# A transformer block with adaptive norms: bias loads, filler products, late norms and the turn back of the sums rearranged

**Profile.** How to read it: one execution, slowest core, us unless ns; L and a number is a source line. 1 busy time by engine, 2 the same in 40 slices (tenths; PEclk the granted TensorE clock), 3 DMA queues, 4 the chain that set the end, 5 groups by cost and what they waited for, 6 DMA issues and landing times. The chain is left out here.

```text
span 454.2 us, 9977 instructions
## 1 busy us (share of the span) xinstructions
PE 428.2 (94%) x3686; PEld 177.0 (39%) x3686; DVE 401.5 (88%) x536; ACT 357.1 (79%) x556; POOL 142.6 (31%) x311
## 2 busy tenths in 40 slices
PE   8798999999999999999999999999999996999795
PEld 8444322222222222222222222222254564766583
DVE  5768999999999999999999999999965699687695
ACT  1754788989989899898998989999877774466773
POOL 5933686222343112221121211212125336700000
PEclk9959999999999999999999999999999998999999
DMA  7233002112021131221212112020000053305321
GB/s 204 30 45 55 3 12 34 24 23 37 13 36 23 26 38 26 36 35 25 35 27 37 23 24 36 15 37 6 6 7 6 7 176 124 107 12 210 108 93 46
DMA packets 22794, 21.21 MB, mean 47 GB/s; under 512 B 8332, under 2 KB 17610, under 8 KB 22746
## 3 DMA queue, kind: packets, MB, share of 16 engines
q1 hardware_dynamic: 19658, 19.43, 20.8%
q0 software_dynamic: 2528, 0.43, 0.7%
q10 hardware_dynamic: 560, 0.72, 0.5%
HBM read 11.77 MB, written 1.11 MB: 28 GB/s over the span
## 5 line engine op out<-in xcount | busy, mean ns | idle before, releaser
L875 DVE TENSOR_REDUCE tile_max<-ps 128x2 f32<-128x1024 f32 x256 | 296.3, 1216 | 11.2 <-PE ps L1201 11.1
L728 ACT ACTIVATE probs<-ps 128x1024 f32<-128x1024 f32 x341 | 264.9, 808 | 33.9 <-PE ps L1219 28.1
L1233 PE MATMUL ps<-probs,VS 128*9 128x256 f32 x2048 | 142.5, 381 | 0.0
L1219 PE MATMUL ps<-QS,KS 51*128 51x512 bf16 x512 | 134.8, 381 | 2.4 <-ACT probs L728 1.5
L1201 PE MATMUL ps<-KS,QS 48*128 48x512 bf16 x512 | 119.8, 390 | 7.7 <-DVE tile_max L875 2.2
L1233 PEld LDWEIGHTS ps<-probs,VS 128*9 128x9 f32 x2048 | 39.3, 89 | 77.1 <-issue 50.2
L468 POOL DMA_DIRECT2D QS<-max_rows x64 | 35.7, 560 | 84.1 <-ACT max_rows L703 84.1
L1219 PEld LDWEIGHTS ps<-QS,KS 51*128 51x128 bf16 x512 | 33.8, 93 | 67.9 <-issue 34.5
L1201 PEld LDWEIGHTS ps<-KS,QS 48*128 48x128 bf16 x512 | 25.5, 93 | 75.7 <-DVE tile_max L875 45.8
L458 POOL TENSOR_TENSOR max_parts<-neg_max,zeros 128x8 bf16<-128x8 f32 x32 | 6.3, 197 | 124.9 <-DVE neg_max L882 121.5
L765 ACT ACTIVATE h1T<-ps,b1T 128x512 f32<-128x512 f32 x32 | 21.9, 684 | 18.5 <-PE ps L1314 18.5
(11 more groups left out here) (172 smaller groups left out, 393.3 us busy)
## 6 DMA issues: line engine op xcount, KB each, us to landing
q_parts<-cw_rows_dram SPq DMA_DIRECT2D x16, 512.0 KB, 3.7
attnT<-o_sb SPq DMA_DIRECT2D x126, 8.0 KB
KS<-k_parts SPq DMA_DIRECT2D x30, 48.0 KB
QS<-q_parts SPq DMA_DIRECT2D x30, 48.0 KB
x_sb<-in_L_attn_qkv_dram SPq DMA_DIRECT2D x4, 256.0 KB, 5.2
QS<-max_rows POOLq DMA_DIRECT2D x64, 3.0 KB, 2.0
w<-in_L_ffn_w_dram SPq DMA_DIRECT2D x16, 64.0 KB, 2.0
sums<-o_sb SPq DMA_DIRECT2D x63, 2.0 KB
```

Of the source, the lines that this page charges most:

```text
L728: nc.scalar.activation(probs[:, first % NH:first % NH + wide, :], ps[:, bank:bank + wide, :], ACT.Exp, scale=SCALE).then_inc(probs_rdy, wide)
L875: nc.vector.tensor_reduce(tile_max[:, (i // KT) % 4, i % KT, :], ps[:, bank:bank + 2, :], AX.X, ALU.max).then_inc(tile_done, 1)
L1219: mm(ps[:, ST0 + h % 3, :], KS[r:r + ROWS, slot, kt * P:(kt + 1) * P], QS[r:r + ROWS, slot, half * HALF:(half + 1) * HALF], start=True, st ...
L1233: ins = mm(ps[c * 32:c * 32 + D + 1, AV, 0:QW], VS[:, 2 * n + a, kt, 0:D + 1], probs[:, (2 * i + a) % NH, q * QW:(q + 1) * QW], start=(kt ...
```

**Starting point.**

- time, median of 3: 456.32 us (455.41 to 459.35)
- the profiled execution: 455.94 us, span 454.2 us
- TensorE matmul busy: 428.2 us, 94%
- VectorE busy: 401.5 us, 88%
- ScalarE busy: 357.1 us, 79%
- GpSimd busy: 142.6 us, 31%
- maxima of the row scores (L875): 296.3 us busy in 256 instructions
- TensorE's mean granted clock: 0.981 of full speed

**Reference program.**

```python
# x (2, 1024, 128); 16 heads of width 8; 8 experts, top 2 of the gate; sa..gb come from c and wmod
h = layernorm(x) * (1 + ca) + sa
q, k, v = split(h @ w_in + b_in)
attn = softmax(q @ k.T / sqrt(8)) @ v            # per head
x = x + ga * (attn @ w_out + b_out)
h = layernorm(x) * (1 + cb) + sb
cw = top2(softmax(h @ gate_w.T + gate_b))         # zero for the other six experts
for e in range(8):                                # every expert sees every token
    y = relu(relu(h @ w1[e] + b1[e]) @ w2[e] + b2[e]) @ w3[e] + b3[e]
    out = out + cw[..., e:e+1] * y
x = x + gb * out
```

**Change tried.**

`b1` and `b2` were loaded element by element as columns; now they are loaded as 16 rows, transposed by TensorE at row score 12 and copied by ScalarE. The loads of `b3` come after those of the first stacks. The lead's filler goes from 7 to 12 products, and 3 more stand in turn 0. The transposes and gates of groups 0 and 1 are spread over more slots of the tail, and visit 0's first relu moves into the tail's turn `TAIL + 5`. The norms of groups 2 and 3 after the attention go from VectorE to ScalarE, with GpSimd computing -mean * rstd, and their transposes come half a visit or a visit later. ScalarE copies the transposed gate weights from PSUM once, with 32 rows, and GpSimd copies them on to `cw_parts`. Visit 2's second layer is read from PSUM by VectorE alone, without ScalarE's relu (`ASIDE`). Entry 0's two groups are turned back in visits 12 and 13.

```diff
+        b12_rows = sb("b12_rows", [2 * NX, P])
+        b12T = sb("b12T", [P, 2 * NX])
-        cwT = attnT[0:NX, :]
+        cwT = attnT[0:4 * NX, :]
-        ASIDE = 3
+        ASIDE = 2
@@ attend_places: step 0 at place 5
-            places, waiting, since = {}, [], 0
+            places, waiting, since = {5: [0]}, [], 0
@@ sync
-            sp.dma_start(b2T[:, :, None], b2.rearrange("n (d u) -> d n u", u=1), allow_slow_non_contiguous=True).then_inc(b12_in, 16)
-            sp.dma_start(b1T[:, :, None], b1.rearrange("n (d u) -> d n u", u=1), allow_slow_non_contiguous=True).then_inc(b12_in, 16)
+            sp.dma_start(b12_rows[0:NX, :], b1).then_inc(b12_in, 16)
+            sp.dma_start(b12_rows[NX:2 * NX, :], b2).then_inc(b12_in, 16)
@@ gpsimd
+            def gate_stack(b):
+                pool.wait_ge(cwT_rdy, GB * (b + 1))
+                if b > 0:
+                    pool.wait_ge(h3_mm, 2)
+                for j in range(GB):
+                    ins = nc.gpsimd.tensor_scalar(cw_parts[:, j, :], cwT[:, cols(b * GB + j)], 0.0, None, ALU.add)
+                ins.then_inc(cw_split, 1)
+            def shift_of(g):
+                at = slice((g - GB) * GT, (g - GB + 1) * GT)
+                link(nc.gpsimd.tensor_scalar(mean_rstd[:, at], mv[:, tiles(g), 0], -1.0, None, ALU.mult))
+                pool.wait_ge(ln_rstd, G + g + 1)
+                nc.gpsimd.tensor_tensor(mean_rstd[:, at], mean_rstd[:, at], rstd[:, tiles(g)], ALU.mult).then_inc(shift_rdy, 1)
+            gate_stack(0)
             split_weights(3)
             rstd_of(GB, G)
+            shift_of(GB)
             split_weights(4)
             rstd_of(GB + 1, G)
+            shift_of(GB + 1)
...
@@ scalar
+                if j == TAIL + 5:
+                    act.wait_ge(b12_rdy, 1)
+                    hidden1(0, 0)
...
+                if j == TAIL + 5:
+                    hidden1(0, 1)
...
-            hidden1(0, 0)
             gate_columns(0)
-            hidden1(0, 1)
-            gate_stack(0)
             for s in range(VISITS):
                 if s + 1 < VISITS:
                     hidden1(s + 1, 0)
+                if s == 3:
+                    normal_rows(GB + 1, x2, G)
                 other_layer(s, 0)
+                if s == 4:
+                    modulate(GB + 1, G, free_bank(GB + 1), 3, 4)
...
                 other_layer(s, 1)
+                if s == 1:
+                    normal_rows(GB, x2, G)
                 if s == 2:
                     modulate(GB, G, free_bank(GB), 3, 4)
-                if s == 3:
-                    modulate(GB + 1, G, free_bank(GB + 1), 3, 4)
@@ vector
-                if s == 1:
-                    ln_norm(x2, GB, G)
-                if s == 2:
-                    ln_norm(x2, GB + 1, G)
...
-                if s == NX + BEHIND + 2:
-                    add_back(0)
-                    add_back(1)
+                if s in (NX + BEHIND + 3, NX + BEHIND + 4):
+                    add_back(s - NX - BEHIND - 3)
@@ tensor
-            keep_busy(7)
+            keep_busy(12)
...
+                if i == 12:
+                    pe.wait_ge(q_hi, G)
+                    pe.wait_ge(b12_in, 32)
+                    tr(B12, b12_rows[:, :], ident[0:2 * NX, 0:2 * NX]).then_inc(b12_mm, 1)
-                if i in (15, 16):
-                    bias_products((i - 15) * NX // 2)
+                if i in (16, 17):
+                    bias_products((i - 16) * NX // 2)
...
+                if j == 0:
+                    keep_busy(3, AV)
...
                     if (s, j) == (2, 0):
                         project_out(GB + 1)
+                    if (s, j) == (2, 1):
                         xn_transposes(GB, G, free_bank(GB))
-                    if (s, j) == (3, 0):
+                    if (s, j) == (4, 0):
                         xn_transposes(GB + 1, G, free_bank(GB + 1))
-                    if (s, j) == (4, 0):
+                    if (s, j) == (4, 1):
                         gate(GB)
                         gate(GB + 1)
...
-                    if (s, j) == (NX + BEHIND + 1, 1):
-                        turn_back(0)
-                        turn_back(1)
+                    if (s, j) in ((NX + BEHIND + 2, 1), (NX + BEHIND + 3, 1)):
+                        turn_back(s - NX - BEHIND - 2)
```

More of the change, by code:

```diff
@@ L62, in adaln_block @@
         gate_b_bc = sb("gate_b_bc", [P, NX])
-        b1T = sb("b1T", [P, NX])
-        b2T = sb("b2T", [P, NX])
+        b12_rows = sb("b12_rows", [2 * NX, P])
+        b12T = sb("b12T", [P, 2 * NX])
+        b1T, b2T = b12T[:, 0:NX], b12T[:, NX:2 * NX]
         b3_rows = sb("b3_rows", [4 * NX, O])
@@ L144, in adaln_block @@
         B3_SUM = ps[0:4 * NX, ST0, 0:O]
+        B12 = ps[:, ST0, O:O + 2 * NX]
         x_in = [sem(f"x_in{g}") for g in range(G)]
@@ L161, in adaln_block @@
         bvo_mm, bvo_rdy, b12_in = sem("bvo_mm"), sem("bvo_rdy"), sem("b12_in")
+        b12_mm, b12_rdy = sem("b12_mm"), sem("b12_rdy")
         shift_in = [sem(f"shift_in{s}") for s in range(4)]
@@ L272, in attend_places @@
                     i = waiting.pop(0)
-                    if 0 <= i < STEPS:
+                    if 0 < i < STEPS:
                         places.setdefault(place, []).append(i)
@@ L331, in _ @@
             sp.dma_start(gate_b_bc[:, :], gate_b.partition_broadcast(P)).then_inc(late_in, 16)
-            for k in range(4):
-                sp.dma_start(b3_rows[k * NX:(k + 1) * NX, :], b3).then_inc(b3_in, 16)
             sp.dma_start(w3_sb[:, :, :], w3.rearrange("n d o -> d n o")).then_inc(w3_in, 16)
-            sp.dma_start(b2T[:, :, None], b2.rearrange("n (d u) -> d n u", u=1), allow_slow_non_contiguous=True).then_inc(b12_in, 16)
-            sp.dma_start(b1T[:, :, None], b1.rearrange("n (d u) -> d n u", u=1), allow_slow_non_contiguous=True).then_inc(b12_in, 16)
+            sp.dma_start(b12_rows[0:NX, :], b1).then_inc(b12_in, 16)
+            sp.dma_start(b12_rows[NX:2 * NX, :], b2).then_inc(b12_in, 16)
             def stack_pair(n):
@@ L379, in _ @@
                 raw_weights(v)
+            for k in range(4):
+                sp.dma_start(b3_rows[k * NX:(k + 1) * NX, :], b3).then_inc(b3_in, 16)
             for u in range(ROUNDS):
@@ L397, in all_rows @@
                     sp.wait_ge(cwT_rdy, GB * (b + 1))
-                    sp.dma_start(cw_dram[:, b * S:(b + 1) * S], cwT[:, b * S:(b + 1) * S]).then_inc(cw_out, 16)
+                    sp.dma_start(cw_dram[:, b * S:(b + 1) * S], cwT[0:NX, b * S:(b + 1) * S]).then_inc(cw_out, 16)
                     sp.wait_ge(cw_out, 16 * (b + 1))
@@ L501, in bias_columns @@
             def bias_columns():
-                pool.wait_ge(b12_in, 32)
+                pool.wait_ge(b12_rdy, 1)
                 link(nc.gpsimd.memset(b2_diag[:, :, :, :], 0.0))
@@ L626, in _ @@
                 split_last(n)
+            gate_stack(1)
         @block.scalar
@@ L678, in _, with normal_rows @@
                     upper_part((n + 2) // 2, n % 2)
-            def normal_rows(g):
-                act.wait_ge(shift_rdy, 1)
-                act.wait_ge(xnT_mm, g - 1)
+            def normal_rows(g, src, done):
+                act.wait_ge(shift_rdy, 1 if not done else g)
+                act.wait_ge(xnT_mm, done + g - 1)
                 for t in range(GT):
                     at = g * GT + t
-                    ins = nc.scalar.activation(xn[:, g % 2, t, :], x_sb[:, at, :], ACT.Identity,
+                    ins = nc.scalar.activation(xn[:, g % 2, t, :], src[:, at, :], ACT.Identity,
                                                bias=mean_rstd[:, at - GB * GT:at - GB * GT + 1], scale=rstd[:, at:at + 1])
                 ins.then_inc(xn_rdy, 1)
-            normal_rows(GB)
+            normal_rows(GB, x_sb, 0)
             act.wait_ge(mod_mm, 3)
@@ L692, in _ @@
             modulate(GB, 0, GATE, 0, 1)
-            normal_rows(GB + 1)
+            normal_rows(GB + 1, x_sb, 0)
             v_by_heads(0)
@@ L705, in _ @@
             rows_of_max(0)
-            for g in range(1, G):
-                v_by_heads(g)
+            v_by_heads(1)
+            v_by_heads(2)
+            act.wait_ge(b12_mm, 1)
+            nc.scalar.copy(b12T[:, :], B12).then_inc(b12_rdy, 1)
+            v_by_heads(3)
             act.wait_ge(b3_mm, 1)
@@ L733, in route_exponent, with hidden1 @@
                 nc.scalar.activation(pr[:, tiles_of(b), :], r_a[:, tiles_of(b), :], ACT.Exp).then_inc(route_exp, 1)
+            def hidden1(v, j):
+                e, at = v % NX, tokens(v, j)
+                act.wait_ge(h1_mm, 2 * v + j + 1)
+                if v >= 2:
+                    act.wait_ge(h2_mm, 2 * (v - 2) + j + 1)
+                nc.scalar.activation(h1T[:, at], ps[:, j, :], ACT.Relu, bias=b1T[:, e:e + 1])
+                nc.scalar.activation(h1_parts[:, 0, at], ps[:, j, :], ACT.Relu, bias=b1T[:, e:e + 1]).then_inc(h1_rdy, 1)
             def ended(j, slots):
@@ L757, in _ @@
                 ended(j, (5, 6))
[L760 to L766, removed]
```

(54 more changed lines are left out.)

**Outcome.** Faster: a run takes 1.5% less time than it did.

The changed kernel took 449.91 us (median of 4 runs, 448.75 to 451.85), the kernel before 456.13: a ratio of 0.9846, 95% interval 0.9809 to 0.9884, so 7.0 us faster (5.3 to 8.7). The runs of one kernel lie some us apart with their mean granted clock: the changed kernel's were 448.75 and 449.36 at 0.992, 450.46 at 0.989 and 451.85 at 0.985. The profiled execution is that last one, the slowest of the four; its span is 450.1 us, against 454.2 before, so the profiled pair shows 4.1 us of the 7.0. Of the executions told of further down, two that took over 1.5% longer than the fastest of their kernel are left out of medians and ratios: one of 456.89 us with the late norms back on VectorE, which is the one that was profiled, and one of 459.26 us with the lead and the tail's spacing alone.

A forecast was written before the change was run, and what follows sets the result against it. The prediction took the kernel as a chain of three stages with different limits, VectorE being full through the long middle one. Gains 3.8 + 3.7 + 2.0 = 9.5 from 456.3 gave 446.8 us, between 443 and 452.

The forecast's parts named there:

- the lead: Before the first row scores: ten more identity passes leave some 0.9 us standing still, the clock holds; gain near 3.8 us.
- the turn back: Entry 0's groups turned back two visits apart: hides most of TensorE's 2.44 us wait for scaled sums; gain 2.0 us.
- The norms: Visits, late norms on ScalarE: the 3.45 us wait and some 2.3 us of half clock go; gain 3.7 us after give-back.
- the early relu: Visit 0's relu in the tail: takes some 1.3 us of ScalarE before the last output, earns about as much behind: 0.
- The feared give-back: Visits: ScalarE's in-order waits for GpSimd's two shifts, VectorE's visit 2 second layer and GpSimd's gate copies give back 2 us.
- The tail: End of the scores to the gates: only visit 0's relu was counted there, costing and earning about the same, so 0.

**Why the prediction held, and which term of it failed.**

The forecast was 446.8 us, in a range of 443 to 452, from three gains: 3.8 us in the lead, 3.7 in the visits, 2.0 at the turn back. Measured were 449.91 us, and a gain of 7.0 us (5.3 to 8.7) where 9.5 had been summed. The two gains in the visits came; the one in the lead did not, and the time lies in the range because the range was wide enough for a term of that size to be missing. The profiled pair, of which the changed kernel's execution was the slowest of four, shows 4.1 us of the gain; where the others, at a higher mean clock, won up to 3 us more, no profile shows.

**The main cause of the gain is the two waits of TensorE taken out of the visits.** Before, TensorE waited 3.45 us for norms by VectorE and 2.44 us for the scaled sums, and ran at half clock for some us behind the first. After, neither wait is there, and the visits with the end take 88.9 us for 94.9, 6.0 us less. With the late norms alone put back on VectorE, and what hangs on them in its old places, visits 0 to 7 took 43.29 us for 40.09. With the turn back alone put back, the last stage took 50.62 us for 48.84. With norms, turn back and visit 0's relu all put back, the kernel took 456.44 us beside 456.28 for the kernel before (ratio 0.998, 0.9955 to 1.0004), where the whole change has 0.9846 (0.9809 to 0.9884).

**The norms: right in size, the give-back from elsewhere.** The wait of 3.45 us and about 2.3 us of half clock were to go, less 2 us given back, 3.7 in all. By its stage in the run that undoes it the part is worth 3.2 us. The ratio of that run gives 0.8 and is too wide to add to it, but the run with norms, turn back and relu all put back has 43.69 us in the same stage. The whole stage gained 4.4 us in the profiled pair: 3.2 by the norms, 0.4 by the early relu, and 0.8 that stays when both are undone, whose cause was not tried. The feared give-back by in-order waits of ScalarE did not come: it waited 0.24 us for GpSimd's shift at the second group and not at all at the first. Something else gave back 1.6 us. At the end of visits 0 to 7 TensorE now waits 0.71 us for the second half of the first hidden layer (`h_parts`) and 0.88 us for the gate weights of entry 1, both from VectorE; before it waited for neither. With the norms, and with them VectorE's gate logits, in their old places, only 0.20 us of this is left; which of the moved parts opens these two waits was not tried apart. The second group's four norms took VectorE 3.71 us with GpSimd at work beside all of them, the first group's 1.51 us with GpSimd beside a part, and 1.10 us in the run with the old norms, where GpSimd stood still; on ScalarE they take 1.64 and 1.66 us. The Trainium skill ("SBUF — State Buffer", section "Who interferes with whom") says that a `tensor_scalar` of VectorE in its two-port mode takes the port pair that GpSimd uses and that one of the two blocks, while ScalarE never waits on anyone. The trace agrees: VectorE's norms stretch beside GpSimd and ScalarE's do not. In which mode the operation ran, no run here shows.

**The turn back: right.** 2.0 us forecast, 1.6 in the two traces, 1.8 by stage with it put back, 2.3 by the ratios. Counted from the second gate transposes, the first product after the old place of the turn back comes 3.7 us earlier (21.9 us for 25.5); of these, 1.5 went over the following visits and 0.6 at the last wait for VectorE.

**The lead: the step that failed.** "[T]en more take about 1.2 and leave some 0.9 us of standing still; I expect the clock to hold." The ten passes did take 1.1 us, but TensorE's work ahead of them ended 0.5 us earlier and the first scores came 0.6 us later, at 21.39 us for 20.80, so it stood still for 2.17 us as before. Where the forecast read the gap as fixed at both ends, both ends moved. The clock fell again, and not for a shorter time that can be laid to the filler: in the five profiles with 12 products its mean over 20 to 44 us was 0.72, 0.72, 0.79, 0.79 and 0.86, for 0.72 before, and the scores took 309.24 to 311.96 us for 310.95. So of the 3.8 us forecast the runs show nothing for certain. The new lead with the tail's spacing, without the rest, gave at most 2 us and perhaps nothing.

The later start is not the new lead's doing. With the whole lead put back as it was the first scores came at 21.33 us, after a pause of 2.91 us. One of two small operations of GpSimd ahead of its loads is longer than before (the first with 0.79 us for 0.27 in the changed kernel, the second with 0.54 for 0.21 with the old lead), each time beside a `TENSOR_TENSOR` of VectorE (`q_parts<-h2T,q_parts`) that before began after both. That accounts for some 0.3 to 0.5 us of the later start; the stretching by VectorE is an inference from what ran side by side.

The value of the clock itself was sized well: with 22 filler products in place of 12 TensorE did not pause, the clock was 1.00 throughout, and the scores took 306.79 us for 310.95, 4.2 us less where 3.8 were forecast. The kernel took 447.72 us; by the ratios (0.9819, 0.9789 to 0.9848) that is 1.2 us less than with 12, which the intervals do not part. The changed lead also has a cost that was not forecast. Early in the attention, near 48 us, VectorE waits 1.20 to 1.27 us for a tile in all six profiles with the new lead, against 0.54 us for its longest wait from 45 to 65 us with the old lead put back. The bias products one score later and the three extra filler products stand there; which of the two it is was not tried.

**The tail: 0 forecast, 2.0 us lost in the profiled pair.** The forecast had a term for the early relu and none for spreading the transposes and gates. Most of the loss is a half clock at 351 to 355 us. In the three profiles of changed kernels without it the tail took 27.75 to 27.97 us, 0.2 to 0.4 more than the 27.53 before. The early relu is a wash: putting it back after the tail shortened the tail by 0.9 us, lengthened visits 0 to 7 by 0.4, and gave no difference that the ratios can tell.

**What to carry to other kernels.**

A filler for a wait is sized to the wait with room on both sides, and the sign that it is enough is that no idle time stands ahead of the next real product and the granted clock holds. With 12 products the scores took 309 to 312 us in five profiles and 311 before; with 22, in the one profile, 307. A wait on the engine that bounds a stage is worth up to its length plus the half clock behind it, if the work that ends it can start earlier or be asked for later, and less where other waits open behind it: 3.2 us here for a wait of 3.45 us with a half clock, 1.8 for one of 2.43. Where executions of one kernel differ by their mean granted clock, as much as 3 us here, the stages of the traces tell more of a part's worth than the medians, and one profile of a kernel does not tell how long its half clock is: with the same lead it lasted 7 to 14 us.

**What the runs showed of the hardware.**

The granted clock fell to half in the tail with no pause ahead of it. Over 345 to 350 us TensorE was busy 5.00 of 5.00 us at 1.00, and over 351 to 355 us busy 4.00 of 4.00 at 0.59. This came in four of the seven profiles with a changed tail, with the relu early or late, and not in the kernel before; what sets it off was not tried and stays open.

Standing still for 2.1 to 2.9 us before the first scores was followed by half clock in the lead in all seven profiles that had it, the kernel before among them. It is not certain all the same: one unprofiled run, with 12 products and the late norms back on VectorE, 449.32 us, had a mean clock of 1.000, though its pauses are not on record. A pause of 2.43 or 2.44 us at the turn back was followed by none in two profiles (1.00 over 425 to 445 us, in the kernel before and with the turn back alone put back), and by a half clock in a third (0.91, with norms, turn back and relu put back). The length of a pause alone does not tell whether the clock will fall.
